# Layer 1 of a four-layer decoder: three ternary weights in one VectorE chain, and the cross attention's output bias added to X by GpSimd

### Which function is being tuned?

```python
# self attention of layer 1: w_qkv is 192 x 128, w_proj is 128 x 128
def ternary_weight(w, g=64):
    wb = w.astype(jnp.bfloat16)
    wg = wb.reshape(-1, g)
    scale = jnp.clip(jnp.mean(jnp.abs(wg), axis=-1, keepdims=True), 1e-08)
    q = jnp.clip(jnp.round(wg / scale), -1, 1)
    wq = (q * scale).reshape(w.shape)
    return wb + jax.lax.stop_gradient(wq - wb)

# cross attention of layer 1: 16 heads of 64; keys and values from the context and from x
out = attention(q, k, v) @ Wout + bout      # Wout 1024 x 128, bout 128
x = x + out
```

### What does the change do?

The layout of layer 1's self attention weights holds the projection's two tiles and the output projection side by side, so that one chain of 14 operations acts on 128 partitions x 384 columns; rows 64 to 127 of the second tile are zeros that were not worked on before. In the cross attention, the matmuls that started each output accumulation with the bias (a row of ones times the bias) go. The bias comes spread over 128 partitions, and GpSimd adds it to X of a sequence when that sequence has been normalised; VectorE's addition of the output product to X waits for it.

```diff
-            raw, raw_out, gain = held["qkv"], held["out"], held["gain"]
+            raw, gain = held["raw"], held["gain"]
...
-            ternary_weights(m, sb, held, [(raw, width), (raw_out, D)])
+            ternary_weights(m, sb, held, [(raw, 3 * P)])
...
-                    raw_out[:, 0, :].rearrange("p (u i a e) -> p u i a e", u=2, a=2, e=HD)[:, :, :, c])
+                    raw[:, 2, :].rearrange("p (u i a e) -> p u i a e", u=2, a=2, e=HD)[:, :, :, c])
...
-    def pe_late(self, pe, order, k, bi, w, bias):
+    def pe_late(self, pe, order, k, bi, w):
...
         for t in range(QT):
-            if bias is not None:
-                nc.tensor.matmul(bank[:, t * P:(t + 1) * P], m.ones[0:1, 0:P], bias, start=True, stop=False)
             for p in range(self.PAIRS):
                 last = nc.tensor.matmul(bank[:, t * P:(t + 1) * P], self.O[:, bi, p, t * P:(t + 1) * P], w[:, p, :],
-                                        start=p == 0 and bias is None, stop=p == self.PAIRS - 1)
+                                        start=p == 0, stop=p == self.PAIRS - 1)
...
+                    if bias is not None:
+                        x = m.X[:, bass.ds(seq * QT, QT), :]
+                        pool.wait_ge(sem.xn_ready, ni + 1)
+                        nc.gpsimd.tensor_tensor(x, x, bias.unsqueeze(1).broadcast_to([P, QT, P]), ALU.add
+                                                ).then_inc(sem.y_ready, 1)
+                        pool.wait_ge(sem.y_ready, ni + 1)
...
                     if norm_out is None:
+                        if bias is not None and li >= NB:
+                            dve.wait_ge(sem.y_ready, li - NB + 1)
                         nc.vector.tensor_tensor(x, bank[:, 0:QT * P].rearrange("p (t d) -> p t d", t=QT), x, ALU.add
                                                 ).then_inc(order.free(("out", k)), 1)
...
-    p["L1_attn"] = dict(qkv=qkv.transpose(1, 0, 2), out=x["L1_attn_w_proj"][:, None],
+    p["L1_attn"] = dict(raw=np.concatenate([qkv.transpose(1, 0, 2), x["L1_attn_w_proj"][:, None]], 1),
...
-        bo=x["L1_xattn_bout"][None], vectors=np.stack([w["ln_x_g"], w["ln_x_b"], w["ln_l_g"], w["ln_l_b"],
+        bo=np.broadcast_to(x["L1_xattn_bout"], (P, D)), vectors=np.stack([w["ln_x_g"], w["ln_x_b"], w["ln_l_g"], w["ln_l_b"],
```

More of the change, by code:

```diff
@@ L2350, in _ @@
                 wide_weave(phases, steps, heads.row_parts, prepare, head, tail,
-                           late=lambda li, k, bi, seq: heads.pe_late(pe, order, k, bi, w, bias))
+                           late=lambda li, k, bi, seq: heads.pe_late(pe, order, k, bi, w))
             @block.gpsimd
```

### Where does the old version spend its time?

The page is one execution under the profiler, slowest core; times in us unless marked ns, Lnnn a source line. Parts: engine busy times, 40 slices in busy tenths (PEclk is TensorE's granted clock), DMA queues, the critical chain, the costliest instruction groups (busy, mean ns, idle before and its releaser), DMA issues. The chain is left out here.

```text
span 5878.8 us, 73229 instructions
## 1 busy us (share of the span) xinstructions
PE 5267.8 (90%) x28002; PEld 2835.2 (48%) x28002; DVE 3004.5 (51%) x6282; ACT 2224.0 (38%) x3896; POOL 1000.2 (17%) x1428
## 2 busy tenths in 40 slices
PE   6998799997998899999979978887889967998999
PEld 2454444443554455555543345554434346885443
DVE  4664633334775555555535546665755433445442
ACT  2332254442443444444434335551133212434443
POOL 1221100001222233333330024441000000000000
PEclk9998999997998999999989989997689968999999
DMA  2000000000000000000000000000000000000000
GB/s 76 1 1 1 1 0 1 0 1 17 1 1 1 1 1 1 1 1 1 1 17 1 1 35 1 1 1 1 1 1 1 18 29 1 1 1 1 1 1 15
DMA packets 9879, 34.57 MB, mean 6 GB/s; under 512 B 1196, under 2 KB 6828, under 8 KB 8516
## 3 DMA queue, kind: packets, MB, share of 16 engines
q1 hardware_dynamic: 8784, 28.17, 1.3%
q10 hardware_dynamic: 756, 1.80, 0.1%
HBM read 27.87 MB, written 2.10 MB: 5 GB/s over the span
## 5 line engine op out<-in xcount | busy, mean ns | idle before, releaser
L2887 PE MATMUL expert_sum<-hidden,L_ffn_weights 128*128 128x512 f32 (+1 forms) x1600 | 839.3, 612 | 1.5 <-DVE hidden L3055 1.4
L3055 DVE TENSOR_TENSOR hidden<-hidden,weight_wide 128x512 f32<-128x512 f32 (+1 forms) x736 | 501.3, 690 | 627.8 <-ACT hidden L2970 582.6
L2970 ACT ACTIVATE hidden<-hidden_up,L_ffn_weights 128x512 f32<-128x512 f32 x576 | 395.3, 687 | 590.6 <-PE hidden_up L2868 590.5
L2868 PE MATMUL hidden_up<-tokens_T,L_ffn_weights 128*128 128x512 f32 x1152 | 587.6, 598 | 0.9 <-ACT hidden L2970 0.9
L2887 PEld LDWEIGHTS expert_sum<-hidden,L_ffn_weights 128*128 128x128 f32 (+1 forms) x1600 | 280.8, 190 | 309.4 <-issue 282.6
L2868 PEld LDWEIGHTS hidden_up<-tokens_T,L_ffn_weights 128*128 128x128 f32 x1152 | 220.6, 193 | 274.6 <-issue 248.2
L2073 ACT ACTIVATE probs_T<-scores_T 128x1024 f32<-128x1024 f32 (+1 forms) x256 | 236.0, 922 | 279.4 <-PE scores_T L2061 278.4
L786 ACT ACTIVATE probs_T<-scores_T 128x1536 f32<-128x1536 f32 x128 | 185.7, 1451 | 396.1 <-PE scores_T L768 396.1
L3043 DVE TENSOR_TENSOR hidden<-hidden_up,gate 128x512 f32<-128x512 f32 (+1 forms) x224 | 154.5, 690 | 315.3 <-ACT gate L2965 314.7
L718 DVE TENSOR_REDUCE negmax<-work 128x4 f32<-128x1024 f32 (+1 forms) x192 | 233.2, 1218 | 137.2 <-PE work L709 137.0
L2113 PE MATMUL values<-probs_T,V 128*64 128x256 f32 (+1 forms) x2048 | 251.5, 366 | 50.6 <-ACT attn_out_T L2142 48.9
(11 more groups left out here) (444 smaller groups left out, 9517.5 us busy)
## 6 DMA issues: line engine op xcount, KB each, us to landing
L_ffn_weights<-L_ffn_weights_dram SPq DMA_DIRECT2D x1, 5244.0 KB, 17.3
L_ffn_weights<-L_ffn_weights_dram SPq DMA_DIRECT2D x1, 4184.0 KB, 17.6
L_ffn_weights<-L_ffn_weights_dram SPq DMA_DIRECT2D x1, 3108.0 KB, 14.5
L_ffn_weights<-L_ffn_weights_dram SPq DMA_DIRECT2D x1, 2276.0 KB, 8.3
L_xattn_weights<-L_xattn_weights_dram SPq DMA_DIRECT2D x1, 2124.0 KB, 8.2
L_xattn_weights<-L_xattn_weights_dram SPq DMA_DIRECT2D x1, 2115.0 KB, 7.7
out_dram<-X SPq DMA_DIRECT2D x1, 2048.0 KB, 8.7
L_attn_weights<-L_attn_weights_dram SPq DMA_DIRECT2D x1, 1184.5 KB, 5.3
```

The costliest lines, as they stand in the source:

```text
L2868: nc.tensor.matmul(m.up_banks[j % 4][0:x.rows, :], x.up, mine, start=True, stop=True).then_inc(sem.hidden_full, 1)
L2887: nc.tensor.matmul(m.y_banks[g % 2][:, :], x.down, hidden[0:x.rows, j % RING, :], start=c == 0 and down_bias is None, stop=c == N - 1).the ...
L2970: nc.scalar.activation(hidden[0:x.rows, j % RING, :], m.up_banks[j % 4][0:x.rows, :], x.act, bias=0.0 if x.bias is None else x.bias).then_ ...
L3055: nc.vector.tensor_tensor(own, own, wide[0:x.rows, n % 3, :], ALU.mult).then_inc(sem.scaled, 1)
```

### How long did it take before?

| what | value |
| --- | --- |
| time, median of 3 | 5868.64 us (5863.0 to 5894.31) |
| profiled execution: time, span | 5880.57 us, 5878.8 us |
| TensorE busy over the span | 5267.8 us (90%) |
| VectorE, ScalarE, GpSimd busy | 51%, 38%, 17% |
| cross attention of layer 1, 2060 to 3000 us: TensorE busy | 877.83 of 940 us, granted clock 1.00 |
| the same stretch: VectorE, ScalarE, GpSimd busy | 493.97, 425.38, 309.05 us |
| around the ternary weights, 1360 to 1390 us: TensorE, VectorE busy | 2.06, 17.30 of 30 us, granted clock 0.59 |

### What happened to the run time?

Change in run time: -0.3%.

| | before | after |
| --- | --- | --- |
| median of 18 runs of each | 5884.58 us (5862.33 to 5908.25) | 5863.31 us (5848.53 to 5877.63) |
| ratio, 95% interval | | 0.997 [0.9958, 0.9982] |
| profiled execution: time, span | 5880.57, 5878.8 us | 5871.06, 5869.3 us |
| cross attention, first to last addition to X (2064.74 to 3064.22; 2077.93 to 3060.32) | 999.48 us | 982.39 us |
| addition to X ahead of the ternary weights to the first normalisation behind them | 26.29 us | 20.94 us |

What follows compares the result with a forecast made beforehand. TensorE was taken to bound layer 1's cross attention. The terms -13.4 (bias), -4.6 (ternary chains) and +0.8 (GpSimd) sum to -17.2 us, or 5851 us, range 5837 to 5869.

Steps and rivals of the forecast that it cites:

- 13.4 from the bias on TensorE: Cross attention's output product: two bias pairs go in each of 16 sequences, 16 x 0.84 = 13.4 us less.
- 4.6 from the ternary chains: Serial stage of ternary weights: two chains of 3.75 us go, the wide one pays 2.9 us more; gain 4.6 us.
- 0.8 given back by GpSimd: GpSimd's new addition, estimated at 0.8 us, shows only once, ahead of the barrier ending the first block: +0.8 us.
- The main cause: Layer 1's cross attention: TensorE bounds the pass, busy 877.8 of 940 us, so work taken off it comes off the time.
- The size of a bias pair: Output product in cross attention: a pair costs 0.42 us, from its start at 2561.07 to the weight matmuls at 2561.49.
- GpSimd's addition is hidden: Cross attention: the addition delays one pair's padded probabilities, which have over 4 us of slack before the sums read them.
- 0.267 us to each of eleven operations: Wide ternary chain: eleven of fourteen operations grow by 256 columns at 1.04 ns a column, 2.9 us in all.

### Why was the prediction right, and which of its terms were off?

The forecast was 17 us less: 13.4 from the bias on TensorE, 4.6 from the ternary chains, and 0.8 given back by GpSimd. Measured were 0.3% less (ratio 0.997, interval 0.9958 to 0.9982, or 17.7 us), and 5863.31 us lie in the range of 5837 to 5869. The forecast time of 5851 us was 12 us low: it started from a median of three, 5868.64 us, while over 18 runs the kernel before takes 5884.58, and the medians fell by 4 us more than forecast. The range held the time because it reached up to the old time itself.

**The main cause** is what was named: TensorE's stream sets the period of the cross attention, and the bias matmuls stood in that stream. Without them a sequence takes 70.58 us in place of 71.60, at a granted clock of 1.00 in both loops. With this half of the change alone the kernel took 5866.14 us (ratio 0.9962, interval 0.994 to 0.9984), and its period was 70.58; with the ternary half alone the period stayed at 71.60.

**The size of a bias pair was too small.** A pair is the two matmul instructions with one row that opened each of a sequence's two output accumulations. The prediction read 0.42 us from the start of a pair to the start of the matmuls behind it. The price is 0.51 us: the sixteen weight matmuls behind a pair took 1.98 us to their successor, while a run of 32 without a pair takes 3.77, or 1.89 per sixteen. A matmul of one row between matmuls of 128 rows held up the stream behind it as well. With the one row made 128, the pair cost 0.23 us. The Trainium skill, in "TensorEngine Tiling (Array Packing)", section "Key Properties", says that a change of the tiling mode drains TensorE; the 0.28 us between a pair of one row and a pair of 128 agree with such a stop on the way in and out, but the trace does not show which mode the one row runs in, so the cause of the 0.28 us stays open. So the term is 16 x 1.01 = 16.2 us and not 13.4.

**The last sequence gained more**, 2.9 us (from the addition to X before its own, 22.60 us became 19.72): its output product comes alone, after a pause in which TensorE waits for VectorE. Before, all of it ran at a granted clock of 0.50 (3055.28 to 3064.20 us), so the two pairs cost 0.69 and 0.72 us there; after, the clock rose within it (a mean of 0.62 from 3054.27 to 3060.30 us), which is worth the other 1.5 us. With pairs of 128 rows the clock rose within it too (0.63), and the stretch took 20.26 us. The 1.9 us beyond the 1.0 were not in the sum.

**GpSimd's addition is hidden**, as argued from the slack. The slack shrank from 4.3 to 2.3 us, by the addition and by TensorE's earlier arrival. With the addition and its waits left out the period was 70.57 us, the same. The one place where the prediction let it show, +0.8 us ahead of the barrier that ends the first block, did not: both kernels take 6.75 us from the last statistics to the next scores, because ScalarE's exponentials end 2.4 us after GpSimd's addition. That step overlooked who reaches the barrier last.

**The ternary chain gave 5.35 us in its own stretch, not 4.6, and the loop behind it did not keep them all.** The prediction took off two of the three chains and charged 0.267 us to each of eleven operations that became 256 columns wider, by a float32 operation on 512 columns against a bfloat16 one on 128. Only those whose second operand is spread over 64 columns, the reduction and the absolute value grew by that; the five others by 0.13 us, and the first, a cast that takes 4.0 us in both kernels, by 0.04. The Trainium skill ("VectorE: DVE Perf Modes", section "Mode 2×_1P — pack two bf16 into one 32-bit read") tells of two results a cycle for packed 16-bit operands with a step of one. The rows agree for the operations between bfloat16 tiles: 0.13 us for 256 columns, against 0.266 where the scale is spread.

What the prediction left out is TensorE's clock behind the chain. From the addition to X ahead of the ternary weights to the first addition to X of the self attention's loop, the kernel took 125.32 us before and 123.09 after, so 3.1 of the 5.35 us were gone. From 85 to 125 us behind that addition the granted clock was 1.00 in both traces with three chains and 0.91 in all four with one. Why it fell there was not tried. To the last addition of that loop the two with three chains took 517.03 and 511.04 us, and the four with one 513.62 to 513.65, so it is not shown that this half shortens the kernel; with it alone the time was 5882.8 us (ratio 0.9995, interval 0.9977 to 1.0014).

**The sum.** Each read in its own stretch, the terms add up to 5.35 + 16 x 1.01 + 1.9 = 23.4 us, 6.2 more than forecast: all of its terms missed in the same direction. The medians differ by 21.3 us; the interval of the ratio, 10.6 to 24.7, holds both 17 and 23.4, so that 17 stands this close to 17.7 is partly luck. From the addition ahead of the ternary weights to the last addition of the cross attention the traces took 1702.85 us before, 1698.10 with the one ternary chain alone, 1677.50 with the bias on GpSimd alone and 1680.15 with both: there the gain is the bias half's. The two profiled executions differ by only 9.5 us, since the one after began with a lower clock: it was 18.8 us behind when it came to the ternary weights, gained 22.7 over these stages, and 5.6 behind them, in stages that the change does not touch.

### What carries over to other kernels?

Look for what stands inside the stream of the engine that sets the period, and move it to one with slack that the timeline shows: 0.73 us of GpSimd work bought 1.0 us of TensorE's per pass. Price a matmul with few rows by the whole stretch with and without it, not by its own row, since part of its price falls on its neighbours. A gain of 0.3% is read more surely from the period of a loop (equal within 0.02 us in each trace) than from times that scatter by 0.8%. A serial stretch ahead of a loop is read to the loop's first result and not only to its own end: of 5.35 us saved, 2.23 arrived there, with TensorE's granted clock at 0.91 in place of 1.00 on the way.

### What did the runs show of the hardware?

The start of the kernel, which the change does not touch, comes in at least two lengths. TensorE's granted clock between 80 and 100 us was 0.70 before and 0.50 after (columns: stretch, length, busy of PE, PEld, DVE, ACT and POOL, granted clock, DMA share, GB/s):

```profile
100.00:120.00 20.00, 19.97 (x135) 10.03 (x134) 13.71 (x18) 8.28 (x16) 5.71 (x7) 1.00 0.01 1
```

```profile
100.00:120.00 20.00, 20.00 (x68) 8.62 (x68) 9.29 (x15) 4.07 (x5) 3.49 (x6) 0.50 0.00 1
```

TensorE is busy through all of both stretches; at 0.50, the lower of its two levels (1.2 of 2.4 GHz), it gets through half as many matmuls. The first addition to X came at 128.2 us before and at 143.2 after. Of six profiled executions three had it at 128 to 129 us and three at about 143: the kernels before, with the bias half alone and with 128 rows; and the kernels after, with the ternary half alone and without any bias. That is 15 us, about as much as the whole change, against 46 us between the fastest and the slowest of the 18 runs before. How much of that scatter it makes is not shown, and what decides between the two was not tried.
